# Halved gates for the first slab, joined loads, 256-wide low parts and a new order on every engine

## The edit

Slab 0's gate banks 0 to 3 are computed in two halves of 256 rows (two matmuls for each half and product, each 256 wide), so that products of rows 0 to 255 need only the first half of `HT`. The three products of a gate (`gate_h`, `gate_l`, `gate_wlo`) and those of the recurrence (`carry_h`, `carry_l`) are separate calls, placed one by one in TensorE's order; the transposition of slab 1 is in two halves, behind banks 0 to 3. `p_slab[h]` now holds one half of the rows with both chunks, so each half of `HT_hi` and of `HT_lo` is one instruction on 128 x 512. For slabs 0 and 1, x and its transpose come in one transfer (4 KB a partition for each half of slab 0). W's load stands directly behind slab 0's, ahead of U's and slab 1's. GpSimd's rests are made in pieces of 256 elements a partition: `W_lo` by output half and gate, `U_lo` by chunk and gate, where `U_lo` was 768 wide and the head's were 512. The six `u_c0` calls have no dummy matmuls between them, and the dummy matmuls at the start number 40, where there were 25. One of two `Tc_T` copies and slab 0's second `HT_hi` half go from VectorE to ScalarE. The order of calls is new on all engines.

```diff
 # SyncE
-            load_slab(0)      # X half, XT half, X half, XT half
-            U ; load_slab(1)  # X, W, XT
+            for h in range(2):
+                sp.dma_start(XX[:, 0, h], xx[:, 0, h]).then_inc(l_x[0, h], 16)
+            sp.dma_start(W[:, :, 0:GATES], wT[:, :, 0:GATES]).then_inc(l_w, 16)
+            sp.dma_start(U[:, :, 0:GATES], uT[:, :, 0:GATES]).then_inc(l_u, 16)
+            sp.dma_start(XX[:, 1], xx[:, 1]).then_inc(l_x[1, 0], 16)
+            sp.dma_start(X2[:, 0], x2[:, 0]).then_inc(l_x[2, 0], 16)
...
 # GpSimd
-            def w_lo(k, q):
-                lo(W_lo[:, k, q], W[:, k, q], W_hi[:, k, q], s_whi, k + 1, s_wlo)
-            def u_lo(k):
-                lo(U_lo[:, k, 0:GATES], U[:, k, 0:GATES], U_hi[:, k, 0:GATES], s_uhi, k + 1, s_ulo)
+            def w_lo(oc, q):
+                c = slice(oc * P, (oc + 1) * P)
+                lo(W_lo[:, :, q, c], W[:, :, q, c], W_hi[:, :, q, c], s_whi, KC, s_wlo)
+            def u_lo(k, q):
+                lo(U_lo[:, k, q], U[:, k, q], U_hi[:, k, q], s_uhi, k + 1, s_ulo)
-            deviation1(0), deviation1(1), deviation2(0), all w_lo, T_lo, deviation1(2),
-            deviation2(1, (0, 2)), deviation2(1, (2, 4)), u_lo(0), u_lo(1), deviation2(2)
+            deviation1(0, 0, 2) ; deviation1(0, 2, TILES)
+            w_lo(0, 0) ; w_lo(0, 1) ; w_lo(0, 2)
+            deviation1(1) ; deviation2(0, 0) ; deviation2(0, 1)
+            w_lo(1, 0) ; deviation1(2) ; u_lo(0, 0) ; w_lo(1, 1)
+            deviation2(1, 0) ; w_lo(1, 2) ; deviation2(1, 1)
+            u_lo(1, 0) ; t_lo() ; u_lo(0, 1) ; u_lo(1, 1) ; u_lo(0, 2) ; u_lo(1, 2)
+            deviation2(2, 0) ; deviation2(2, 1)
...
 # VectorE
-            residual(0, 0) ... layernorm(0, (0, 2)), score_max(1), layernorm(0, (2, 4)), h_lo(0, (0, 2)),
-            HT_hi copies, normalise(1), h_lo(0, (2, 4)), the biases, stats1(2), score_max(2),
-            residual(1, 0), max_scaled(2), residual(1, 1), stats2(1, *), normalise(2), layernorm(1, *)
+            residual(0, 0) ; stats1(1, 0) ; stats1(1, 1) ; score_max(1) ; stats2(0, 0) ; max_scaled(1)
+            residual(0, 1) ; layernorm(0, 0) ; stats2(0, 1) ; normalise(1) ; stats1(2, 0) ; h_lo(0, 0)
+            layernorm(0, 1) ; stats1(2, 1) ; bias_first() ; score_max(2) ; h_lo(0, 1)
+            residual(1, 0) ; stats2(1, 0) ; max_scaled(2) ; residual(1, 1) ; stats2(1, 1)
+            layernorm(1, 0) ; layernorm(1, 1) ; normalise(2)
...
 # TensorE
+            def gate_pass(g, t, i, h, w, ht, start=False, stop=False):
+                oc, q = gate_of(i)
+                bank = p_ring[(first["gates", g, t] + i) % RING]
+                for k in range(KC):
+                    last = mm(bank[:, half(h)], w[:, k, q, oc * P:(oc + 1) * P],
+                              ht[:, STEPS * g + t, k, half(h)],
+                              start=(start and k == 0), stop=(stop and k == KC - 1))
+                return last
-            keep_warm(25, p_ring[0])
+            keep_warm(WARM, p_ring[0])        # WARM = 40
...
-            h_turn(0, (0, 2)) ; scores(2, 0, 2) ; h_turn(0, (2, 4)) ; scores(2, 2, 4)
-            gate_w(0, 0, 0) ; probs_turn(1) ; gate_w(0, 0, 1) ; attend(1)
-            gate_w(0, 0, 2) ; gate_w(0, 0, 3) ; gate_w(0, 0, 4)
-            probs_turn(2) ; h_turn(1) ; gate_w(0, 0, 5) ; gate_w(0, 1, 0) ; attend(2)
+            h_turn(0, 0) ; scores(2) ; gate_h(0, 0, 0, 0) ; probs_turn(1) ; gate_h(0, 0, 3, 0)
+            gate_l(0, 0, 0, 0) ; gate_l(0, 0, 3, 0) ; gate_wlo(0, 0, 0, 0)
+            h_turn(0, 1) ; attend(1, 0) ; gate_wlo(0, 0, 3, 0)
+            # second halves of banks 0 and 3, banks 1 and 2 by halves, attend(1, 1) among them
+            h_turn(1, 0) ; gate_h(0, 0, 4) ; gate_wlo(0, 0, 3, 1) ; gate_h(0, 0, 5) ; h_turn(1, 1)
+            probs_turn(2) ; gate_l(0, 0, 5) ; gate_h(0, 1, 0) ; gate_l(0, 0, 4)
+            gate_wlo(0, 0, 4) ; gate_wlo(0, 0, 5) ; scores(3) ; attend(2, 0)
...
```

More of the change, by code:

```diff
@@ L368, in _ @@
[L368 to L373, removed]
+            deviation1(2)
+            u_lo(0, 0)
+            w_lo(1, 1)
+            deviation2(1, 0)
+            w_lo(1, 2)
+            deviation2(1, 1)
+            u_lo(1, 0)
@@ L375, in _ @@
+            t_lo()
+            u_lo(0, 1)
+            u_lo(1, 1)
+            u_lo(0, 2)
+            u_lo(1, 2)
+            deviation2(2, 0)
+            deviation2(2, 1)
+            w_head_lo(0)
+            w_head_lo(1)
+            u_head_lo(0)
+            deviation1(3)
+            u_head_lo(1)
+            deviation2(3, 0)
+            deviation2(3, 1)
+            output(0, 0)
+            output(0, 2)
+            output(1, 0)
+            output(1, 2)
         @block.scalar
@@ L393, in probs_T_copy, with exponentials @@
[L393 to L405, removed]
+            def exponentials(s, h):
+                act.wait_ge(s_ebias, TILES * s + (2 * h + 2 if s == 0 else TILES))
+                for j in (2 * h, 2 * h + 1):
+                    nc.scalar.activation(probs[:, s, j], p_score(s, 2 * h if s == 0 else 0)[:, j * KEYS:(j + 1) * KEYS], ACT.Exp,
+                                         bias=exp_bias[:, s, j:j + 1], scale=rstd1[:, s, j:j + 1],
+                                         accum_out=row_sum[:, s, j:j + 1]).then_inc(s_exp, 1)
@@ L407, in gate_tanh, with probs_T_copy, h_hi @@
+            def probs_T_copy(s, a=0, b=TILES):
+                act.wait_ge(s_pT, TILES * s + b)
+                to = (probs_T, probs_T_hi)[s // STEPS]
+                rows = slice(a * P, b * P)
+                nc.scalar.copy(to[:, s % STEPS, rows], p_turn(s, a)[0:KEYS, rows]).then_inc(s_pTc, b - a)
+            def h_hi(s, h):
+                act.wait_ge(s_hT, upto(s, h))
+                nc.scalar.copy(HT_hi[:, s, :, half(h)], both(p_slab[h])).then_inc(s_hhi, 1)
             def gate_tanh(g, t, i):
@@ L503, in _ @@
+            head_tanh(0, 2)
+            gate_tanh(1, 1, 2)
+            head_tanh(0, TILES - 1, 0)
+            gate_tanh(1, 1, 3)
             c_hi(1, 1, 0)
+            gate_tanh(1, 1, 4)
             gate_tanh(1, 1, 5)
             c_hi(1, 1, 1)
-            for j in range(TILES):
-                head_tanh(1, j)
+            head_tanh(0, TILES - 1, 1)
+            head_tanh(1, 0)
+            head_tanh(1, 1)
+            head_tanh(1, 2)
+            head_tanh(1, TILES - 1, 0)
+            head_tanh(1, TILES - 1, 1)
@@ new lines, in layernorm, with h_lo @@
+                dve.wait_ge(s_rstd2, TILES * s + 2 * h + 2)
+                for j in (2 * h, 2 * h + 1):
+                    nc.vector.tensor_scalar(H[:, s % 2, j], x_row(s, j), mv2[:, s, j, 0:1], rstd2[:, s, j:j + 1],
+                                            ALU.subtract, ALU.mult).then_inc(s_h, 1)
+            def h_lo(s, h):
+                dve.wait_ge(s_hhi, upto(s, h))
+                nc.vector.tensor_tensor(HT_lo[:, s, :, half(h)], both(p_slab[h]),
+                                        HT_hi[:, s, :, half(h)].bitcast(F32), ALU.subtract).then_inc(s_hlo, 1)
@@ L703, in _ @@
+            memsets()
+            w_centered(0)
+            w_centered(1)
+            bias_centered()
+            stats1(0, 0)
+            tc_copy(0)
+            score_max(0, 0, 2)
+            stats1(0, 1)
+            max_scaled(0, 0, 2)
+            score_max(0, 2, TILES)
+            max_scaled(0, 2, TILES)
             normalise(0, 0, 2)
             normalise(0, 2, TILES)
-            stats1(1)
             residual(0, 0)
+            stats1(1, 0)
+            stats1(1, 1)
+            score_max(1)
@@ L761, in _ @@
             probs_lo(3)
-            state(0, 1, 0)
+            state_keep(0, 1, 0)
+            state_keep(0, 1, 1)
+            state_sum(0, 1, 0)
+            state_add(0, 1, 1)
             residual(3, 0)
+            state_keep(1, 0, 0)
+            state_sum(0, 1, 1)
+            stats2(3, 0)
+            layernorm(3, 0)
+            c_lo(0, 1, 0)
+            c_lo(0, 1, 1)
             residual(3, 1)
-            c_lo(0, 1, 0)
-            stats2(3, 0)
             stats2(3, 1)
-            state(0, 1, 1)
@@ new lines, in _ @@
+            layernorm(3, 1)
+            h_lo(3, 0)
+            state_add(1, 0, 0)
+            head_bias(0, 1)
+            state_sum(1, 0, 0)
+            h_lo(3, 1)
+            head_bias(0, 2)
+            c_lo(1, 0, 0)
+            state_add(1, 0, 1)
+            state_keep(1, 0, 1)
+            head_sum(0, 0)
+            last_c(0)
+            state_sum(1, 0, 1)
+            c_lo(1, 0, 1)
+            head_sum(0, 1)
+            head_sum(0, 2)
+            last_sum(0, 0)
+            state_keep(1, 1, 0)
@@ new lines, in _ @@
+            state_add(1, 1, 0)
+            state_sum(1, 1, 0)
+            output(0, 1)
+            state_keep(1, 1, 1)
+            output(0, TILES - 1, 0)
+            c_lo(1, 1, 0)
+            state_add(1, 1, 1)
+            state_sum(1, 1, 1)
+            last_sum(0, 1)
+            head_bias(1, 0)
+            c_lo(1, 1, 1)
```

(214 more changed lines are left out.)

699 lines of the change are left out of this document (307 added, 392 removed).

## What the kernel has to compute

```python
x = x + xattn(layernorm(x), ctx)      # softmax attention over 77 keys, 2 x 1024 rows of 256
x = x + ffn(layernorm(x))

def xattn(p, q):
    trans_q = einsum('bqh,oh->bqo', q, W) + b
    att = softmax(einsum('bph,bqh->bpq', p, trans_q))
    return relu(einsum('bph,oh->bpo', einsum('bpq,bqh->bph', att, q), W) + b)

def ffn(x):                           # a recurrence of 2 steps over 1024 rows, then the head
    for xt in x:
        f = sigmoid(xt @ wf.T + c @ uf.T + bf); i = sigmoid(xt @ wi.T + c @ ui.T + bi)
        g = tanh(xt @ wc.T + c @ uc.T + bc);    c = f * c + i * g
    return tanh(einsum('tbi,oi->tbo', x, wo) + c @ uo.T + bo)
```

## Baseline

| what | value |
|---|---|
| time, two runs | 111.41 and 115.67 us, median 113.54 us |
| profiled execution | 111.0 us, span 109.2 us, mean granted clock 0.976 |
| TensorE busy | 99.3 us (91%) |
| VectorE / ScalarE / GpSimd busy | 77.8 / 45.8 / 29.6 us |
| first gate matmul of slab 0 starts | 21.63 us |
| 35 to 40 us: TensorE busy, granted clock | 4.08 of 5 us, 0.66 |
| 40 to 100 us: TensorE busy, granted clock | 60 of 60 us, 1.00 |
| 105 to 109.2 us: TensorE busy | 0 us |
| DMA rate, slices of 2.73 us from 2.7 us on | 258, 248, 419, 417, 404, 332, 347 GB/s |

### Profiler output for the unedited kernel

The page is one execution under the profiler, slowest core; times in us unless marked ns, Lnnn a source line. Parts: engine busy times, 40 slices in busy tenths (PEclk is TensorE's granted clock), DMA queues, the critical chain, the costliest instruction groups (busy, mean ns, idle before and its releaser), DMA issues.

```text
span 109.2 us, 1758 instructions
## 1 busy us (share of the span) xinstructions
PE 99.3 (91%) x597; PEld 87.3 (80%) x597; DVE 77.8 (71%) x194; ACT 45.8 (42%) x99; POOL 29.6 (27%) x44
## 2 busy tenths in 40 slices
PE   7999999889990899999999999999999999999920
PEld 7998989848770889898888888899988888899910
DVE  0666798998989299999158999782997024078980
ACT  5005883618640372602953537460542222542440
POOL 2006057992289000059400022000450000000450
PEclk9999999999999589999999999999999999999996
DMA  3879999900000000000000000000055000000055
GB/s 83 258 248 419 417 404 332 347 9 0 0 0 0 0 0 6 3 0 0 0 0 0 6 0 6 0 0 0 6 192 171 21 0 0 0 0 0 6 192 192
DMA packets 5433, 9.06 MB, mean 83 GB/s; under 512 B 432, under 2 KB 3888, under 8 KB 5424
## 3 DMA queue, kind: packets, MB, share of 16 engines
q1 hardware_dynamic: 5424, 8.95, 23.1%
HBM read 6.85 MB, written 2.10 MB: 82 GB/s over the span
## 4 chain that ended last, share of the span: by engine, by line
PE 60%; DVE 15%; POOL 3%; issue 3%; DVEq 0%; ACT 0%; POOLq 0%
PE p_ring L903 25%; PE p_ring L919 15%; PE p_ring L936 8%; DVE H L579 5%; PE p_slab L864 3%; PE p_scores L811 2%; PE p_probsT L959 1%; PE p_scores L959 1%; PE p_slab L959 1%; DVE HT_lo L588 1%; DVE st L522 1%; DVE bias L723 1%; POOL rstd L330 1%; POOL rstd L320 1%; PE p_slab L846 1%
## 5 line engine op out<-in xcount | busy, mean ns | idle before, releaser
L419 ACT ACTIVATE gate<-p_ring,bias 128x512 f32<-128x512 f32 x24 | 16.4, 686 | 16.8 <-PE p_ring L919 15.2
L903 PE MATMUL p_ring<-HT_hi,W_hi 128*128 128x512 f32 x48 | 15.9, 412 | 0.4 <-DVE bias_u L726 0.4
L903 PE MATMUL p_ring<-HT_lo,W_hi 128*128 128x512 f32 x48 | 15.2, 398 | 0.1
L903 PE MATMUL p_ring<-HT_hi,W_lo 128*128 128x512 f32 x48 | 15.2, 399 | 0.0
L349 POOL TENSOR_TENSOR X<-head,X 128x512 f32<-128x512 f32 x4 | 5.2, 1298 | 34.3 <-ACT head L433 34.3
L903 PEld LDWEIGHTS p_ring<-HT_lo,W_hi 128*128 128x128 f32 x48 | 9.1, 189 | 2.7 <-DVE HT_lo L588 0.5
L903 PEld LDWEIGHTS p_ring<-HT_hi,W_lo 128*128 128x128 f32 x48 | 9.3, 194 | 2.1
L903 PEld LDWEIGHTS p_ring<-HT_hi,W_hi 128*128 128x128 f32 x48 | 8.7, 194 | 2.4 <-DVE bias_u L726 0.6
L579 DVE TENSOR_SCALAR H<-X,mv,rstd 128x256 f32<-128x256 f32 x16 | 9.1, 622 | 0.9 <-POOL rstd L330 0.8
L428 ACT ACTIVATE C_hi<-C 128x512 fp32r<-128x512 f32 x8 | 5.0, 631 | 10.6 <-DVE C L620 10.6
L433 ACT ACTIVATE head<-head 128x512 f32<-128x512 f32 (+1 forms) x10 | 5.2, 547 | 9.0 <-DVE head L650 7.8
(11 more groups left out here) (140 smaller groups left out, 230.8 us busy)
## 6 DMA issues: line engine op xcount, KB each, us to landing
X<-x SPq DMA_DIRECT2D x3, 512.0 KB, 6.4
XT<-xT SPq DMA_DIRECT2D x3, 512.0 KB, 8.1
out<-X SPq DMA_DIRECT2D x6, 256.0 KB, 2.2
U<-uT SPq DMA_DIRECT2D x1, 768.0 KB, 7.4
W<-wT SPq DMA_DIRECT2D x1, 768.0 KB, 9.3
X<-x SPq DMA_DIRECT2D x2, 256.0 KB, 4.7
XT<-xT SPq DMA_DIRECT2D x2, 256.0 KB, 5.4
out<-X SPq DMA_DIRECT2D x4, 128.0 KB, 2.0
```

Source lines behind the costliest of these rows:

```text
L419: nc.scalar.activation(gate[:, q, oc], p_ring[n % RING][:], ACT.Tanh, bias=bias[:, c:c + 1], scale=1.0 if q == 2 else 0.5).then_inc(s_act, 1)
L903: last = mm(p_ring[n % RING][:], (W_hi, W_lo)[a][:, k, q, oc * P:(oc + 1) * P], (HT_hi, HT_lo)[b][:, s, k], start=((a, b, k) == (0, 0, 0)) ...
```

## Expected

TensorE is full from 40 to 100 us, so when this dense stretch begins sets the end. Span 109.2 - 2.5 - 1.5 - 1.0 + 0.5 = 104.7 us, with 1.8 us more 106.5; likeliest 107.3 us, range 103.8 to 111.3 us.

## Timing with the edit

Run time went up by 3.4%.

The change made the kernel slower: 115.82 us (median of 11 executions, 114.74 to 117.18) against 112.14 us of the kernel before, measured beside it; the ratio is 1.034, 95% interval 1.028 to 1.040.

The account below looks back on a forecast made before the run.

Parts of the forecast that it names:

- the first gates start 1 us earlier: Before the dense stretch: W comes earlier and first gates need half a slab, so gates start about 1 us before 21.63 us.
- 1.5 us of clock loss comes back: Slab 1's transposition and the next twelve gate matmuls on TensorE: of 1.7 us lost to low clock, 1.5 us returns.
- new waits: VectorE's denser order: short waits added, 0.5 us set against the gains.
- The dense stretch: TensorE from 40 to 100 us: full at full clock, with next to none of its work removed by the change.
- the tail: Behind the last matmul: claimed to stay as it was.
- the hole: TensorE's 3.2 us wait for slab 1's H before its transposition, put down to GpSimd holding up VectorE; 2.5 us expected back.
- The rival whose number came true: Before the first gates: first H 2 us later, TensorE without dummies at half clock, 116 us; chance of slower 0.05.

## Review

### Why the prediction was wrong

**The main cause.** The changed kernel took 115.8 us against 112.1 us because TensorE ran at half its clock from 13 to 33 us (granted clock 0.50, that is 1.2 GHz, where the kernel before had 1.00 until 35 us), and slab 0's first gate started at 30.3 us and not at 21.6 us. The change had moved the first four of the twelve `u_c0` matmuls (128x1) out of TensorE's wait for slab 0's first probabilities, and had dropped the dummy matmul behind each of the twelve. Adding dummy matmuls in two places, 36 in that wait and one after each `u_c0` matmul, removed the loss: 112.4 us, ratio 0.995 (0.984 to 1.006), with the first gate at 26.0 us. Neither place was enough alone (ratio 1.016 with the wait filled, 1.038 with the dummies in `u_c0`). Taken the other way, the kernel before without its `u_c0` dummies, one part of the change by itself, lost 1.9%.

**The step that failed: the first gates start 1 us earlier.** The forecast took an earlier W and gates on half a slab as what sets the first gate. Neither did. W landed earlier (10.6 us, before 14.1 us, by the list of DMA issues), but ScalarE rounded it at the same time, now behind the copy of the first turned probabilities (first row the changed kernel, second row the kernel before):

```profile
14.29 1.56 ACT L437 CAST W_hi<-W 128x768 fp32r<-128x768 f32 x2
...
14.19 1.56 ACT L438 CAST W_hi<-W 128x768 fp32r<-128x768 f32 x2 [0.61 <-DMA W<-wT]
```

So W was rounded by 15.9 us in both kernels, almost 6 us ahead of the first gate of the kernel before: the first gate did not wait for it in either. It stands in TensorE's order behind slab 0's attention, slab 1's scores, the `u_c0` matmuls and sixteen score matmuls of slab 2, and from 13.23 us to the first gate TensorE has no wait of 0.2 us or more, so this path took the half clock in full: the turn of the first probabilities came 1.2 us later (13.23 against 12.01 us), and from there to the first gate it took 17.0 us where it had been 9.6 us. Forecast -1.0 us, measured +8.6 us.

**The step that fell with it: 1.5 us of clock loss comes back.** The half clock behind slab 1's wait (36 to 39 us) did go, but a stretch some six times as long appeared in front. The sum put that at nothing: it reckoned the clock only where the old trace had lost it, and not where the diff took away what had kept TensorE fed.

**What held.** Slab 1's transposition no longer waits 3.2 us; its halves run at full clock. That is not only because TensorE comes to it later: from the start of slab 1's attention to the end of its `H` it took 9.7 us before (26.05 to 35.77) and 7.0 us in the changed kernel (33.81 to 40.77). From the first gate to the last matmul the kernel took 80.3 us where it had taken 82.7 us, 2.5 us less, against a forecast of about 3.5 us (2.5 and 1.5 less 0.5 for new waits). The half clock reached some 3 us past the first gate, to 33 us, which by an estimate (half of 3 us) costs 1.5 us and covers the shortfall; the new waits were 0.7 and 0.3 us where 0.5 us had been allowed. The dense stretch (but for these two waits) and the tail stayed as they were said to.

**The reason given for the hole was half right.** The forecast put the hole down to VectorE being held up by GpSimd, and expected cutting `U_lo` to 256 and moving it to cure that. Cutting did not free VectorE: in the changed kernel an instruction on four elements a partition took 3.34 us, where its like takes 0.17 us, beside `T_lo` and the pieces of `U_lo`. Slab 1's `H` took 0.7 us again with no piece of `U_lo` beside it (one at 35.4 us, the others from 43.8 us on), so the move is what the trace speaks for; no run undid the move or the cut alone. The Trainium skill, "SBUF — State Buffer", section "SBUF: two separate sides", says that VectorE and GpSimd share a port pair as an exclusive lock, which whichever takes it first (on VectorE's side only certain instructions) keeps for a whole instruction. The trace agrees as far as durations show it, and goes further: the 3.34 us lasted across `T_lo` and several pieces of `U_lo` that followed one another (0.7 us each).

**The rival whose number came true was underpriced, and its first link did not hold.** The prediction named it: slab 0's `H` comes 2 us later behind `W_lo` pieces and slab 1's statistics, TensorE without its dummies idles and falls to half clock before the first gates, 116 us. It gave slower a chance of 0.05. The half clock and the 116 us came, but the clock fell at 13 us, long before slab 0's `H` (25.25 us), for which TensorE did not wait at all; with slab 0's work put ahead of those pieces and statistics again, and no dummies, the kernel took 116.5 us (ratio 1.042). So that the number fits is in part luck. The trace of before showed twelve dummies in the very stretch where TensorE had only small work, and the diff removed them; that asked for a far higher chance. The Trainium skill, "TensorE: Matmul & The Clock Gate", section "What's actually happening", says that the slow clock is the default and that recent activity releases it. The traces agree on two levels, 0.50 and 1.00, and that dummies gave 1.00 back (16 to 24 us with both sets, 0.50 there without). That the slow level is the default shows only in the durations of the first dummies (last point below). And in the changed kernel the clock stayed at 0.50 from 15 to 30 us with TensorE shown busy 14.98 of 15 us.

**Where the expected gain stayed.** With most of the lost clock given back the changed kernel is level with the kernel before, not 4 us ahead. In the profiled execution with both sets of dummies the first gate came at 26.0 us, 4.35 us late, and the stretch behind it was 2.8 us shorter (79.9 us). Of the lateness 2.9 us stood ahead of the turn of the first probabilities (14.92 against 12.01 us): the 36 dummies ran mostly at 0.50 here, took 3.62 us and ended 1.7 us after the probabilities were ready. Three more kernels with both sets of dummies moved the wait, and each trace shows the clock at 0.50 again behind it, from 24 to 28 us. With slab 1's load put ahead of W (ratio 1.006) TensorE waited 2.6 us for slab 0's `H`; with slab 0's early work on VectorE and GpSimd also put ahead of slab 1's (0.994), 2.3 us for slab 1's exponentials; with the first gates then moved ahead of slab 1's softmax (111.5 to 115.5 us), 2.25 us for slab 1's probabilities. So the front of the new order seems to be bound by these chains, and it takes about as much as the back gives. The clock that is still lost there is probably not the whole of it: of the executions compared in two of these kernels (ratios 1.003, with the early order and both sets of dummies, and 0.994) three had a granted clock of 0.984 and took 111.0 to 112.1 us, the others at 0.961 to 0.969 took 111.1 to 112.6 us. Which of the calls would have to move for the gain to show is open; no run settled it, and none filled the last wait with dummies.

### What to carry to other kernels

Before taking dummy matmuls out or moving what stands between them, look at the granted clock of that stretch and price it at half rate: here 20 us at half rate cost more than all that the change saved. Ask also what the first gate, or whatever opens the dense stretch, waits for in the old trace, before counting on an earlier load. A busy share near 100% says nothing on the clock, so read the clock column beside it. And do not count on cutting long GpSimd instructions where the pieces run back to back: here VectorE stood 3.3 us beside them all the same, so put them where VectorE has nothing urgent.

### What the runs showed of the hardware that was not expected

- The clock fell without a long wait: in the kernel before without its dummies TensorE was busy 2.00 of 2 us in each stretch from 12 to 18 us, its longest wait from 10 us on was 0.4 us, and the granted clock went from 1.00 to 0.50. With the dummies in place it stayed at 1.00 there.
- Once lost, the clock did not come back in work that the profile shows as 100% busy: 0.50 from 13 to 33 us in the changed kernel, until the gates had begun. With both sets of dummies it was lost at 11 us and back before 15 us, while the 36 dummies ran.
- A VectorE instruction on 128 x 4 elements took 3.34 us, at another place 0.17 us, beside GpSimd instructions that ran back to back: `T_lo` (1.9 us) and 256-wide pieces of about 0.7 us each.
- The clock row shows 1.00 from the start of every trace, but the 40 dummies at the start of the changed kernel took 4.42 us, 0.11 us each. That is nearer to 36 dummies that ran mostly at 0.50 (3.62 us, 0.10 us each) than to 36 at 1.00 (2.28 us, 0.06 us each). An estimate from these: TensorE was at the lower level there, and the row does not show it.
